# Routing weights of a mixture of experts: transposed on VectorE in 32x32 blocks instead of on TensorE

### What is the reference?

```python
# x: (32, 32, 256), 32 sequences; L0_cond_weights: (200, 32, 32); 64 experts, top 8
w = weights[conditions]                               # one 32x32 matrix a sequence
x1 = jnp.einsum('bct,bcd->bdt', x, w)                 # 1024 tokens of 256
logits = x1 @ gate_w.T                                # (1024, 64)
topv, topi = jax.lax.top_k(logits, 8)
rw = softmax(topv)
W = zeros((N, 64)).at[arange(N)[:, None], topi].set(rw)
gu = jnp.einsum('nh,eih->nei', x1, gu_w)              # every expert on every token
gate, up = gu[..., :64], gu[..., 64:]
inter_w = silu(gate) * up * W[:, :, None]
out = jnp.einsum('nei,ehi->nh', inter_w, dp_w)
sh_inter = silu(x1 @ sh_gate_w.T) * (x1 @ sh_up_w.T)
out = out + sigmoid(x1 @ sh_gate1_w.T) * (sh_inter @ sh_down_w.T)
return x + out
```

### What does the change do?

The four PE transposes of a half and the ScalarE copy behind them are removed. `route` is widened from 65 to 96 columns a block, the last 31 zeroed by GpSimd. DVE transposes 32x32 blocks: for a half, 4 blocks of tokens by 3 groups of 32 columns, one instruction of 384 elements a partition. After it partition 32q + e holds expert e of each group, for the tokens 32q + t of each of the four blocks. Five transfers a half store it, so that a half's row in DRAM has its tokens in the order (q, b, t) rather than (b, q, t), and GpSimd reads the broadcast row with an access pattern that puts them back, in runs of 32. DVE's new instruction stands directly behind the normalisation of its half.

```diff
--- before.py
+++ after.py
@@ -94,9 +94,9 @@
         small = sb("small", [128, 2, 4 * TOP + 4])
         denom = sb("denom", [128, 2, 8])
         recip = sb("recip", [128, 2, 8])
-        route = sb("route", [128, BLOCKS, EXPERTS + 1])
+        route = sb("route", [128, BLOCKS, 96])
+        route_u = sb("route_u", [128, 2, 3, 128])
         logit_t = sb("logit_t", [LOGITS, TOKENS])
-        route_t = sb("route_t", [EXPERTS + 1, TOKENS])
         ident = sb("ident", [128, 128])
 
         gu_raw = sb("gu_raw", [128, 2, KC * 256])
@@ -149,8 +149,8 @@
         shifted_ready = sem("shifted_ready")
         exp_ready = sem("exp_ready")
         route_ready = sem("route_ready")
-        route_t_ps_ready = sem("route_t_ps_ready")
-        route_t_ready = sem("route_t_ready")
+        route_pad = sem("route_pad")
+        route_turned = sem("route_turned")
         route_out = sem("route_out")
         gu_hi_ready = sem("gu_hi_ready")
         gu_ready = sem("gu_ready")
@@ -227,8 +227,14 @@
 
             def store_route(half):
                 n = slice(half * HALF, (half + 1) * HALF)
-                sp.wait_ge(route_t_ready, half + 1)
-                sp.dma_start(routing_dram[:, n], route_t[:, n]).then_inc(route_out, 16)
+                sp.wait_ge(route_turned, half + 1)
+                for q in range(4):
+                    rows = slice(32 * q, 32 * q + 32)
+                    at = slice(half * HALF + 128 * q, half * HALF + 128 * q + 128)
+                    sp.dma_start(routing_dram[0:EXPERTS, at].rearrange("(g e) x -> e g x", g=2),
+                                 route_u[rows, half, 0:2, :]).then_inc(route_out, 16)
+                sp.dma_start(routing_dram[EXPERTS, n].rearrange("(q x) -> q x", q=4),
+                             route_u[0:128:32, half, 2, :]).then_inc(route_out, 16)
 
             def load_route(p, s, n, arrived):
 
@@ -239,11 +245,11 @@
 
             halves = [slice(0, HALF), slice(HALF, TOKENS)]
             store_route(0)
-            sp.wait_ge(route_out, 16)
+            sp.wait_ge(route_out, 80)
             load_route(0, 0, halves[0], route_first_in[0][0])
             store_route(1)
             load_route(1, 1, halves[0], route_first_in[1][0])
-            sp.wait_ge(route_out, 32)
+            sp.wait_ge(route_out, 160)
             load_route(0, 0, halves[1], route_first_in[0][1])
             load_route(1, 1, halves[1], route_first_in[1][1])
             sp.dma_start(sh_route_bc[:, :], routing_dram[EXPERTS:EXPERTS + 1, :].to_broadcast([INNER, TOKENS])
@@ -295,6 +301,7 @@
             pool.wait_ge(ident_step, 1)
             pool.affine_select(out=ident[:, :], in_=ident[:, :], compare_op=ALU.not_equal, fill=1.0,
                                base=0, pattern=[[-1, 128]], channel_multiplier=1).then_inc(ident_step, 1)
+            pool.memset(route[:, :, EXPERTS + 1:], 0.0).then_inc(route_pad, 1)
             pool.wait_ge(table_row_ready, 1)
             pool.indirect_dma_start(
                 out=gathered[:, :], out_offset=None, in_=cond_w,
@@ -310,18 +317,20 @@
                     pool.wait_ge(route_first_in[s][half], 32)
                 elif half == 0:
                     pool.wait_ge(route_in[s], i * 32)
-                pool.tensor_tensor(inter[:, j, :], inter[:, j, :],
-                                   route_bc[:, s, half * HALF:(half + 1) * HALF], ALU.mult
-                                   ).then_inc(weighted, 1)
+                value = inter[:, j, :].rearrange("p (b q t) -> p b q t", b=4, q=4)
+                pool.tensor_tensor(value, value,
+                                   route_bc[:, s, half * HALF:(half + 1) * HALF].rearrange(
+                                       "p (q b t) -> p b q t", b=4, q=4), ALU.mult).then_inc(weighted, 1)
 
             for j in range(SLOTS):
                 weight(0, j, True)
             pool.wait_ge(sh_route_in, 16)
             for half in range(2):
                 pool.wait_ge(sh_gated, half + 1)
-                pool.tensor_tensor(sh_inter[:, half, :], sh_inter[:, half, :],
-                                   sh_route_bc[:, half * HALF:(half + 1) * HALF], ALU.mult
-                                   ).then_inc(sh_weighted, 1)
+                value = sh_inter[:, half, :].rearrange("p (b q t) -> p b q t", b=4, q=4)
+                pool.tensor_tensor(value, value,
+                                   sh_route_bc[:, half * HALF:(half + 1) * HALF].rearrange(
+                                       "p (q b t) -> p b q t", b=4, q=4), ALU.mult).then_inc(sh_weighted, 1)
             with pool.Fori(1, PAIRS // 2) as i:
                 for j in range(SLOTS):
                     weight(i, j, False)
@@ -377,11 +386,6 @@
                 act.wait_ge(logit_t_ps_ready, half + 1)
                 act.activation(logit_t[:, half * HALF:(half + 1) * HALF], acc[0:LOGITS, half, :], ACT.Copy
                                ).then_inc(logit_t_ready, 1)
-
-            def route_t_copy(half):
-                act.wait_ge(route_t_ps_ready, half + 1)
-                act.activation(route_t[:, half * HALF:(half + 1) * HALF], acc[0:EXPERTS + 1, half, :], ACT.Copy
-                               ).then_inc(route_t_ready, 1)
 
             def router_exp(half):
 
@@ -420,12 +424,10 @@
             router_exp(0)
             silu(0, 0, True)
             silu(0, 1, True)
-            route_t_copy(0)
             split_gu(1, 0, False)
             silu(0, 2, True)
             router_exp(1)
             silu(0, 3, True)
-            route_t_copy(1)
             shared_silu(0)
             shared_silu(1)
             shared_split_dp()
@@ -565,6 +567,14 @@
                                   recip[:, half, 0:4].rearrange("p (b e) -> p b e", e=1)
                                   .to_broadcast([128, 4, EXPERTS]), ALU.mult).then_inc(route_ready, 1)
 
+            def route_turn(half):
+
+                dve.wait_ge(route_pad, 1)
+                dve.wait_ge(route_ready, 2 * half + 2)
+                dve.transpose(route_u[:, half, :, :].rearrange("p g (b t) -> p b g t", b=4),
+                              route[:, 4 * half:4 * half + 4, :].rearrange("p b (g e) -> p b g e", g=3)
+                              ).then_inc(route_turned, 1)
+
             def shared_split_gu():
                 dve.wait_ge(sh_gu_hi_ready, 1)
                 dve.tensor_tensor(sh_gu_lo[:, :], sh_gu_raw[:, :], sh_gu_hi[:, :].bitcast(f32), ALU.subtract
@@ -596,11 +606,13 @@
             split_dp(0, 0)
             split_dp(0, 1)
             router_normalise(0)
+            route_turn(0)
             gate(0, 0, True)
             gate(0, 1, True)
             router_shift(1)
             gate(0, 2, True)
             router_normalise(1)
+            route_turn(1)
             split_gu(1, 0)
             gate(0, 3, True)
             shared_gate(0)
@@ -679,14 +691,6 @@
                     mm = pe.transpose(acc[:, 2 + half, b * LOGITS:(b + 1) * LOGITS], logit_t[:, n],
                                       ident[0:LOGITS, 0:LOGITS])
                 mm.then_inc(logits_ready, 1)
-
-            def route_transpose(half):
-
-                pe.wait_ge(route_ready, 2 * half + 2)
-                for b in range(4):
-                    mm = pe.transpose(acc[0:EXPERTS + 1, half, b * 128:b * 128 + 128],
-                                      route[:, 4 * half + b, :], ident[:, :])
-                mm.then_inc(route_t_ps_ready, 1)
 
             def product(i, j, part, bank, done):
 
@@ -773,11 +777,9 @@
             logits_transpose(1)
             product(0, 0, 1, up_ps, up_done)
             gate_up(0, 1, True)
-            route_transpose(0)
             gate_up(0, 2, True)
             gate_up(0, 3, True)
             pe.wait_ge(sh_gu_ready, 1)
-            route_transpose(1)
             shared_gate_up(0)
             shared_gate_up(1)
```

### Where does the old version spend its time?

The page is one execution under the profiler, slowest core; times in us unless marked ns, Lnnn a source line. Parts: engine busy times, 40 slices in busy tenths (PEclk is TensorE's granted clock), DMA queues, the critical chain, the costliest instruction groups (busy, mean ns, idle before and its releaser), DMA issues.

```text
span 286.2 us, 4459 instructions
## 1 busy us (share of the span) xinstructions
PE 280.4 (98%) x1264; PEld 232.4 (81%) x1264; DVE 167.9 (59%) x261; ACT 112.4 (39%) x219; POOL 108.8 (38%) x75
## 2 busy tenths in 40 slices
PE   7999999999999999999999999999999999999995
PEld 7788888788888888888888888888888888888883
DVE  1778555866555456665545566655545666555553
ACT  2768542444443223444432234444322344443230
POOL 2000494443443344433424444334334443343340
PEclk9999999999999999999999999999999999999999
DMA  4621589543244444433244444423444443432204
GB/s 119 217 77 59 165 281 228 135 127 103 84 101 101 126 128 128 128 96 111 68 119 119 128 128 127 113 88 94 107 111 128 128 128 97 115 98 56 73 0 147
DMA packets 17696, 33.55 MB, mean 117 GB/s; under 512 B 2746, under 2 KB 8378, under 8 KB 17692
## 3 DMA queue, kind: packets, MB, share of 16 engines
q1 hardware_dynamic: 17644, 33.37, 41.9%
q0 software_dynamic: 48, 0.13, 0.2%
HBM read 32.18 MB, written 1.31 MB: 117 GB/s over the span
## 4 chain that ended last, share of the span: by engine, by line
PE 94%; DMA 2%; DVE 1%; issue 1%; ACT 0%; DVEq 0%; ACTq 0%; POOLq 0%
PE gate_ps L649 10%; PE acc L651 10%; PE gate_ps L651 10%; PE acc L649 10%; PE gate_ps L650 10%; PE acc L650 10%; PE up_ps L649 10%; PE up_ps L651 10%; PE up_ps L650 10%; PE acc L661 1%; DMA gathered<-in_cond_w,table_row 1%; DMA itok_sb<-in_itok 1%; PE acc L735 0%; PE acc L734 0%; PE acc L687 0%
## 5 line engine op out<-in xcount | busy, mean ns | idle before, releaser
L313 POOL TENSOR_TENSOR inter<-inter,route_bc 128x512 f32<-128x512 f32 x64 | 103.9, 1625 | 163.3 <-DVE inter L511 132.1
L517 DVE TENSOR_TENSOR inter_lo<-inter,inter_hi 128x512 fp32r<-128x512 f32 x64 | 74.5, 1167 | 0.2 <-ACT inter_hi L366 0.2
L352 ACT ACTIVATE dp_hi<-dp_raw 128x256 fp32r<-128x256 f32 x32 | 13.3, 419 | 150.8 <-PE acc L651 150.8
L502 DVE TENSOR_TENSOR dp_lo<-dp_raw,dp_hi 128x256 fp32r<-128x256 f32 x32 | 14.9, 468 | 92.2 <-ACT dp_hi L352 92.2
L649 PE MATMUL gate_ps<-h_hi,gu_hi 128*128 128x512 f32 x128 | 50.1, 391 | 0.2 <-DVE gu_lo L496 0.2
L511 DVE TENSOR_TENSOR inter<-silu_sb,up_ps 128x512 f32<-128x512 f32 x64 | 44.0, 687 | 10.6 <-ACT silu_sb L359 5.3
L649 PE MATMUL up_ps<-h_hi,gu_hi 128*128 128x512 f32 x128 | 49.9, 390 | 0.0
L650 PE MATMUL gate_ps<-h_lo,gu_hi 128*128 128x512 f32 x128 | 49.8, 389 | 0.0
L651 PE MATMUL gate_ps<-h_hi,gu_lo 128*128 128x512 f32 x128 | 49.8, 389 | 0.0
L651 PE MATMUL up_ps<-h_hi,gu_lo 128*128 128x512 f32 x128 | 49.8, 389 | 0.0
L650 PE MATMUL up_ps<-h_lo,gu_hi 128*128 128x512 f32 x128 | 49.8, 389 | 0.0
(11 more groups left out here) (79 smaller groups left out, 199.8 us busy)
## 6 DMA issues: line engine op xcount, KB each, us to landing
route_bc<-routing_dram SPq DMA_DIRECT2D x60, 256.0 KB, 3.8
gu_raw<-in_gu_w SPq DMA_DIRECT2D x32, 256.0 KB, 3.9
dp_raw<-in_dp_w SPq DMA_DIRECT2D x32, 128.0 KB, 2.0
x_sb<-in_x SPq DMA_DIRECT2D x2, 512.0 KB, 3.4
route_bc<-routing_dram SPq DMA_DIRECT2D x8, 128.0 KB, 2.9
xt_sb<-in_x_t SPq DMA_DIRECT2D x1, 1024.0 KB, 8.2
out_t<-out_sb SPq DMA_DIRECT2D x3, 256.0 KB, 2.1
routing_dram<-route_t SPq DMA_DIRECT2D x2, 130.0 KB
```

Source lines behind the costliest of these rows:

```text
L313: pool.tensor_tensor(inter[:, j, :], inter[:, j, :], route_bc[:, s, half * HALF:(half + 1) * HALF], ALU.mult).then_inc(weighted, 1)
L352: act.activation(dp_hi[:, s, :], dp_raw[:, s, :], ACT.Copy).then_inc(dp_hi_ready, 1)
L502: dve.tensor_tensor(dp_lo[:, s, :], dp_raw[:, s, :], dp_hi[:, s, :].bitcast(f32), ALU.subtract).then_inc(dp_ready, 1)
L517: dve.tensor_tensor(inter_lo[:, j, :], inter[:, j, :], inter_hi[:, j, :].bitcast(f32), ALU.subtract).then_inc(inter_ready, 1)
```

### How long did it take before?

| what | value |
|---|---|
| time, median of 3 runs (range) | 287.82 us (287.46 to 287.97) |
| the profiled execution | 287.74 us, span 286.2 us |
| TensorE (PE) busy | 280.4 us, 98% |
| DVE busy | 167.9 us, 59% |
| ACT (ScalarE) busy | 112.4 us, 39% |
| POOL (GpSimd) busy | 108.8 us, 38% |
| granted clock of TensorE | 1.0 over the span |

### Faster or slower?

New time over old: 1.0042, so close to no change.

| | before | after |
|---|---|---|
| median | 287.45 us (20 runs, 287.31 to 289.24) | 288.99 us (20 runs, 287.44 to 290.35) |
| ratio | | 1.0042, 95% interval 1.0028 to 1.0055 |
| profiled execution | 287.74 us, span 286.2 us | 289.21 us, span 287.4 us |

The kernel became slower by about 0.4% (the medians differ by 1.54 us, 0.5%). Its times fall in two groups: 5 of the 20 runs took 287.44 to 287.65 us, the other 15 took 288.58 to 290.35.

The account below looks back on a forecast made before the run. TensorE was taken to bound the kernel; of at most 0.88 us from removed transposes, waits left 0.1 to 0.3 us gained, and later stores counted nothing. Forecast 287.6 us, range 286.9 to 288.9; faster 0.2, same 0.5, slower 0.3.

Parts of the forecast that it names:

- at most 0.88 us could be won: Start of TensorE's chain of waits: removing two groups of four transposes, 0.44 us each, gains at most 0.88 us.
- waits would take most of it: TensorE waits for gating products in both halves, resuming about 28.75 in the second; only 0.1 to 0.3 us gained.
- the new DVE transpose takes 0.6 us and fits the idle time of the first half: DVE, first half: 384 elements a partition take some 0.6 us, within 0.83 us idle; second half's gating product ends near 28.7.
- five issues take about 2 us: Store queue: 0.33 to 0.41 us an issue; second half's weights about 1 us later, some 3 us to spare, nothing counted.
- an access pattern in runs of 32 has no effect in the steady loop: GpSimd's product takes 1.6 us once per 4.1 us; reading in runs of 32 can slow it without effect there.
- the way to slower: GpSimd's product takes 2.5 us or more, refills and splits late, TensorE waits 1 to 2 us once: 289.3; slower 0.3.

### Why was the prediction wrong?

**The main cause.** The kernel lost 1.54 us in the medians (287.45 to 288.99), 0.4% by the ratio of the runs, because DVE's split of the down weights, 0.42 us when GpSimd is idle, stood 3.10 us behind GpSimd's products with the routing weights. DVE's next split, of gate and up weights, came late by that, and TensorE, which needs it, stood idle for 0.90 us and went on 1.06 us late. The split came in such a bad moment because the change stores the routing weights by five transfers a half from one queue. Counted against TensorE's matmuls, the first load behind the second half's stores was issued 1.2 us later and the first load of the second half's weights 0.84 us later. GpSimd's products behind them started 0.9 us later (the first pair's second half, unit (0, 1)) to 0.55 us later (the next pair's first half, unit (1, 0)).

Both links are shown by runs. With GpSimd's products of units (1, 0) and (1, 1) held back until the splits were done, 288.06 us was measured and the split took 0.73 us. With the old kernel's store merely cut in five, 289.31 us and a split of 3.52 us. With two of the second half's five stores moved to a second queue, 287.48 us, level with 287.59 of before on that chip.

The position of two instructions tells most of it: GpSimd's product of unit (1, 0), and DVE's split `dp_lo`. Times are counted from the first router matmul of the one profiled execution; the last column has the median of the kernel and, in brackets, that execution. "Three stores" is the changed kernel with three stores a half in place of five, "plain read" the changed kernel without the access pattern in GpSimd's product, "no transposes" the old kernel without its TensorE transposes and with zeros stored as weights.

| kernel | product (1, 0) starts | split `dp_lo` starts, takes | median (this execution) |
|---|---|---|---|
| before, no transposes | 28.42 | 30.09, 1.15 us | 287.83 (287.97) |
| before | 29.36 | 29.66, 1.27 us | 287.45 (287.74) |
| changed, two store queues | 29.43 | 29.64, 2.62 us | 287.48 (288.61) |
| changed | 29.91 | 29.64, 3.10 us | 288.99 (289.21) |
| changed, three stores | 29.94 | 29.67, 3.10 us | 288.67 (288.67) |
| changed, plain read | 29.99 | 29.66, 3.16 us | 288.63 (289.44) |
| before, five stores | 30.34 | 29.65, 3.52 us | 289.31 (289.05) |
| changed, products held back | 31.97 | 29.70, 0.73 us | 288.06 (287.88) |

But for the first row, where TensorE itself was late, the split hardly moves, since it waits for a down product of TensorE. GpSimd's products move with the loads. Where the product of (1, 0) starts just behind the split's request (the four rows of 3.10 to 3.52 us), the split waits out the product that runs and both that follow.

**Step by step.**

- *That TensorE bounds the kernel, that at most 0.88 us could be won (two groups of transposes, 0.44 us each), and that waits would take most of it.* Right, and the waits took nearly all. By the starts of the matmuls around them the two groups cost 0.44 and 0.43 us. Waits of 0.36 and 0.30 us stand in their place, for the gating products (DVE's products of silu and up) that had been named, and with the slow step behind each wait they cost 0.43 and 0.41. Forecast: 0.1 to 0.3 us gained; measured up to the first down product: 0.02. The forecast let TensorE go on as soon as a gating product ended, where the first wait ended some 0.12 us later, and it left out the slow step behind the second.
- *That the new DVE transpose takes 0.6 us and fits the idle time of the first half.* Right: 0.58 us, and the gating products behind it start where they did (21.04 less 0.40, against 20.63). In the second half it made the gating product 0.22 us late (28.37 less 0.40, against 27.75), where 0.26 had been forecast. The Trainium skill, page "VectorE: DVE Perf Modes", section "The three transpose paths", says that DVE transposes in 32x32 blocks only; no run here tried a larger one.
- *That five issues take about 2 us, that the second half's weights come about 1 us later, and that this costs nothing because the products that need them have some 3 us to spare.* This is the step that failed: it cost 1.06 us of TensorE's time. Five issues took 2.4 to 2.5 us, and the lateness was right: the first GpSimd product that needs the second half's weights started at 35.21 instead of 33.90, 0.9 us later against TensorE. The weights were also in time, though with less than 3 us to spare: the down product that reads the result began 1.7 us after its last input was ready (38.39, 40.12), 2.3 us before the change (37.44, 39.74). But slack of data says nothing on whom the moved instruction stands in the way of. In DVE's chain of split, gating product and split, the last result (`gu_lo`) was ready at 44.79 before, 0.39 us ahead of the matmul that waits for it (45.18). Where TensorE really waited, that matmul started 0.13 us behind the split's end (46.49, 46.62), so 0.26 us was to spare. The moved products made the first split 1.83 us longer (3.10 against 1.27), of which the last split gave back 0.51 (0.68 against 1.19): 1.83 - 0.51 - 0.26 is 1.06, what the matmuls came late.
- *That an access pattern in runs of 32 has no effect in the steady loop.* Right: 1619 ns against 1625, and reading plainly left the kernel at 288.63 us. (The 4.1 us between two products does not come out of 286 over 64, which is 4.5. It is the step of the steady loop, as from the matmul of 41.10 to that of 45.18, so the conclusion stands.)
- *That the way to slower is a longer product on GpSimd, which queues and makes refills late.* The end of that story happened (a late split, a wait of about 1 us once), its beginning did not: no product was longer, they were only later. The forecast put 0.3 on slower for a reason that was not the one, so that its 289.3 lies near the measured 288.99 is luck.

DVE standing still for whole GpSimd instructions is what the Trainium skill states: "SBUF — State Buffer", section "SBUF: two separate sides", describes a port pair that DVE instructions with two SBUF inputs and GpSimd share as an exclusive lock, held for a whole instruction, the loser blocked. The rows agree: in the changed kernel the split ended 0.3 us after GpSimd's last product (44.99, 45.29), while the gating product, with one input in PSUM, took 0.68 us beside a running product (43.01 in the kernel before, GpSimd busy from 42.76 to 44.24).

**What the two groups of times are.** Five runs of the changed kernel, at 287.44 to 287.65 us, are level with before. No profile of one of them was taken, so that they are those in which DVE was let in early is inferred. The same handover did fall both ways in near equal positions: 1.27 us before and 2.62 us with two store queues.

**What stays open.** Every kernel but the one before spends 1.74 to 1.87 us outside its span, the one before 1.47 to 1.59, so about 0.27 us of the 1.5 lies outside the profiled span. It comes with the changed kernel and with both variants of the old one, so it belongs to no single part of the change; its cause was not found. It is about half of the 0.49 us that the kernel with held-back products lacked to be level with before; why 5 of its 12 runs took 288.53 to 289.28 us is open too. The profiled execution also began its matmuls 0.40 us later, since the gathered weights took 3.4 us to arrive instead of 3.0; that scatters in all kernels (first router matmul from 12.15 to 12.94).

### What carries over to other kernels?

Before an off-path step is called free, ask not only whether its result comes in time but which instructions of a shared resource it will now meet, and how much slack those have: here loads issued 0.8 to 1.2 us later cost TensorE 1.06 us, some 16 us further on, through an engine that reads none of them. Work removed from a bound engine is worth only what its next wait leaves: of 0.87 us of transposes 0.02 was left. When several small transfers replace one, count their issues on the queue and the time until the last of them lands, and look for a second queue that idles.

### What did the runs show of the hardware that was not expected?

- A DVE instruction that waits for GpSimd is not always let in when GpSimd's current instruction ends. With GpSimd's instructions queued back to back it stood through one, two or three of them (1.27, 2.62, and 3.10 to 3.52 us for a split of 0.42).
- Reading 512 elements in sixteen runs of 32 costs GpSimd's fp32 product nothing (1619 ns; 1624 with the changed kernel's read made plain, 1625 before).
- DVE's transpose of 384 fp32 elements a partition took 0.58 us, that of 256 took 0.45.
- A route store cut into a few transfers costs 0.3 to 0.7 us of the issuing queue each (five took 2.4 us, three took 1.8), and single ones took more (1.34 us on SyncE's queue, 1.09 on ScalarE's). With three, the wait until they had landed took back what the fewer issues had saved.
- The first matmul behind a wait or behind the transposes is followed by the next after 0.30 to 0.34 us, where 0.23 is the rule.
